# A scan over 16 states with TensorE's queue reordered: the sum taken three steps back and placed between the B and the C broadcast

**Profile.** How to read it: one execution, slowest core, us unless ns; L and a number is a source line. 1 busy time by engine, 2 the same in 40 slices (tenths; PEclk the granted TensorE clock), 3 DMA queues, 4 the chain that set the end, 5 groups by cost and what they waited for, 6 DMA issues and landing times. The chain is left out here.

```text
span 488.2 us, 9074 instructions
## 1 busy us (share of the span) xinstructions
PE 383.4 (79%) x2247; PEld 273.0 (56%) x2248; DVE 287.9 (59%) x819; ACT 262.2 (54%) x613; POOL 267.7 (55%) x265
## 2 busy tenths in 40 slices
PE   2989479999970799587777877777989499999930
PEld 2756479999960323132222322247657499899930
DVE  6668114444433697988988889868681134444423
ACT  5444126555640869677767677667433055555620
POOL 3478705544554004778788787840677435444534
PEclk9999969999995799799999999987689789999985
DMA  8612625777725000000000000000114626677717
GB/s 238 185 50 87 229 47 148 200 192 203 205 72 172 0 0 0 1 1 0 0 0 0 0 0 0 0 1 2 38 56 113 219 63 181 181 208 188 203 31 233
DMA packets 38909, 45.76 MB, mean 94 GB/s; under 512 B 6194, under 2 KB 23368, under 8 KB 38880
## 3 DMA queue, kind: packets, MB, share of 16 engines
q1 hardware_dynamic: 34192, 36.94, 27.4%
q0 software_dynamic: 4544, 8.47, 4.9%
q10 hardware_dynamic: 144, 0.00, 0.0%
HBM read 34.82 MB, written 11.49 MB: 95 GB/s over the span
## 5 line engine op out<-in xcount | busy, mean ns | idle before, releaser
L619 ACT ACTIVATE place<-bank,place 128x128 f32<-128x128 f32 x312 | 89.2, 369 | 93.8 <-PE bank L1175 93.8
L459 POOL DMA_INDIRECT back<-slot_y,slot_x x78 | 76.6, 982 | 95.9 <-DVE slot_y L919 80.0
L448 POOL DMA_INDIRECT slots<-rows,slot x64 | 66.1, 1034 | 49.8 <-DVE rows L847 31.8
L510 POOL TENSOR_TENSOR place<-place 128x512 f32<-128x512 f32 x64 | 79.9, 1270 | 15.1 <-DVE place L1046 14.8
L1190 PE MATMUL bank<-wproj,place 128*128 x624 | 85.1, 280 | 1.6 <-ACT place L619 0.9
L1175 PE MATMUL bank<-place 128*128 128x128 f32 x624 | 85.8, 283 | 0.0
L1046 DVE TENSOR_TENSOR_SCAN place<-bank,place 128x512 f32<-128x512 f32 x64 | 80.9, 1264 | 2.3
L1298 PE MATMUL bank<-place,ident 128*128 128x512 f32 x128 | 69.8, 629 | 13.9 <-POOL place L510 13.8
L1175 PEld LDWEIGHTS bank<-place 128*128 128x128 f32 x624 | 79.2, 199 | 0.1
L1190 PEld LDWEIGHTS bank<-wproj,place 128*128 128x128 f32 x624 | 77.4, 195 | 3.1 <-issue 2.7
L717 ACT ACTIVATE bank<-back_sb,a_neg 128x512 f32<-128x512 f32 x64 | 44.3, 692 | 30.6 <-DVE place L1046 29.3
(11 more groups left out here) (149 smaller groups left out, 470.1 us busy)
## 6 DMA issues: line engine op xcount, KB each, us to landing
place<-in_L_ffn_Wfc_b_dram SPq DMA_DIRECT2D x78, 258.0 KB, 3.3
slot_x<-slots SPq DMA_DIRECT2D x78, 65.0 KB, 2.2
back_sb<-back SPq DMA_DIRECT2D x8, 512.0 KB, 6.5
back<-slot_y,slot_x POOLq DMA_INDIRECT x78, 3.4
slots<-pad_rows SPq DMA_DIRECT2D x16, 65.0 KB, 1.9
xres<-_attn_hidden_states_dram SPq DMA_DIRECT2D x4, 256.0 KB, 4.0
slots<-rows,slot POOLq DMA_INDIRECT x64, 2.5
out_dram<-xres SPq DMA_DIRECT2D x4, 256.0 KB, 2.4
```

The costliest lines, as they stand in the source:

```text
L448: pool.indirect_dma_start(out=slots_dram[:, :], out_offset=bass.IndirectOffsetOnAxis(ap=slot[:, k, t:t + 1], axis=0), in_=rows[:, k, t, :] ...
L459: pool.indirect_dma_start(out=back_dram[:, :], out_offset=bass.IndirectOffsetOnAxis(ap=slot_x[:, r, ID:ID + 1].bitcast(I32), axis=0), in_= ...
L510: pool.tensor_tensor(seen[:, c, :], state[:, c, :], c_sb[:, c, :], ALU.mult).then_inc(seen_ok, 1)
L619: ins = nc.scalar.activation(slot_h[:, r % NEAR, h, :], bank[FC_BANK[r % NEAR]][:, h * P:(h + 1) * P], ACT.Gelu_apprx_tanh, bias=slot_w[:, ...
```

**Starting point.**

| | before |
|---|---|
| median of 3 runs | 489.99 us (488.22 to 491.66) |
| the profiled execution: its time | 489.93 us |
| the profiled execution: its span | 488.2 us |
| TensorE matmul busy | 383.4 us (79%) |
| VectorE busy | 287.9 us (59%) |
| GpSimd busy | 267.7 us (55%) |
| ScalarE busy | 262.2 us (54%) |
| mean granted TensorE clock | 0.915 of full speed |

**Task.**

```python
def _selective_scan(u, delta, A, Bm, Cm, Dp):      # d = 128, l = 2048, n = 16 states
    dA = jnp.exp(jnp.einsum('bdl,dn->lbdn', delta, A))
    dBu = jnp.einsum('bdl,bnl,bdl->lbdn', delta, Bm, u)
    Ct = jnp.transpose(Cm, (2, 0, 1))
    h0 = jnp.zeros(dA.shape[1:], dA.dtype)
    def step(h, inp):
        dA_t, dBu_t, C_t = inp
        h = dA_t * h + dBu_t
        return (h, jnp.einsum('bdn,bn->bd', h, C_t))
    _, ys = jax.lax.scan(step, h0, (dA, dBu, Ct))
    y = jnp.transpose(ys, (1, 2, 0))
    return y + u * Dp[None, :, None]
...
x = x + 0.5 * _L0_ffn_ref(_layernorm(x, axis=-1), ...)
x = x + _L0_attn_ref(_layernorm(x, axis=-1), ...)
x = x + 0.5 * _L0_ffn_ref(_layernorm(x, axis=-1), ...)
```

**Patch.**

`broadcast` is split into `broadcast_b` and `broadcast_c`, with the same waits for each as before. In step s, TensorE had: B of s+1, C of s+1, the sum of s-2. It now has: B of s+1, the sum of s-3, C of s+1. After the last step one more sum is left to be made, three in place of two.

```diff
-                def broadcast(n, c):
-
-                    s = n * NCH + c
+                def broadcast_b(n, c):
                     cs = slice(c * CH, (c + 1) * CH)
-                    if known(n) and n == 0 and c >= 2:
+                    first = known(n) and n == 0
+                    if first and c >= 2:
                         pe.wait_ge(parts_ok, c + 1)
                     if c:
                         pe.wait_ge(driven, n * (NCH - 1) + c)
-                    elif not known(n) or n:
+                    elif not first:
                         pe.wait_ge(b_copied, n)
-                    if known(n) and n == 0 and c < 2:
+                    if first and c < 2:
                         pe.wait_ge(parts_ok, c + 1)
                         pe.wait_ge(max_ok, c + 1)
                         pe.wait_ge(abs_ok, c + 1)
                     nc.tensor.matmul(bank[0][:, :], pick_of(n), parts[:, cs], start=True, stop=True).then_inc(b_ps, 1)
+
+                def broadcast_c(n, c):
+                    s = n * NCH + c
+                    cs = slice(c * CH, (c + 1) * CH)
                     if not known(s) or s >= 1:
                         pe.wait_ge(c_copied, s)
                     else:
...
                 def sums(n, c):
-                    for_b, for_sum = ahead(n, c, 1), ahead(n, c, -2)
-                    if for_b:
-                        broadcast(*for_b)
+                    after, for_sum = ahead(n, c, 1), ahead(n, c, -3)
+                    if after:
+                        broadcast_b(*after)
                     if for_sum:
                         add_state(*for_sum)
+                    if after:
+                        broadcast_c(*after)
 
 
                 pe.wait_ge(rest_ok, NCH)
                 pe.wait_ge(low_ok, NCH)
-                broadcast(0, 0)
+                broadcast_b(0, 0)
+                broadcast_c(0, 0)
                 scan_steps(pe, sums)
+                add_state(STATES - 1, NCH - 3)
                 add_state(STATES - 1, NCH - 2)
                 add_state(STATES - 1, NCH - 1)
```

**After the run.** The kernel now needs 3.2% less time.

| | before | after |
|---|---|---|
| median | 489.95 us (488.22 to 491.66, 4 runs) | 474.3 us (473.4 to 475.2, 4 runs) |
| the profiled execution: time, span | 489.93, 488.2 us | 474.81, 473.1 us |
| TensorE busy | 383.4 us (79%) | 382.9 us (81%) |
| VectorE busy | 287.9 us (59%) | 286.8 us (61%) |
| GpSimd busy | 267.7 us (55%) | 268.3 us (57%) |

The ratio is 0.9681, with a 95% interval of 0.9641 to 0.9721: 3.2% faster. The busy times are almost unchanged; only idle time went.

What follows compares the result with a forecast made beforehand. VectorE was taken to set the scan's pace, with GpSimd nearly a second limit. The terms summed as 490.0 - 13.0 (VectorE's wait for B) + 0.5 (GpSimd) = 477.5 us, with a range of 474.5 to 482.5 us.

Steps and rivals of the forecast that it cites:

- the size of the wait: In the scan, VectorE's wait for the B broadcast goes: 15 states times about 0.87 us, 13 us.
- The allowance for GpSimd: In the scan, GpSimd at about 6.7 us a state becomes nearly a second limit; 0.5 us is taken off the gain.
- The other side: In the scan, C behind a sum delays ScalarE's copy and the decay: 492 us; chance of slower by over 1%: 0.03.

**Why the prediction was right in its mechanism and 0.2 us outside its range.**

**The cause.** The forecast said that the kernel gains because the B broadcast of the next state's second chunk no longer queues behind TensorE's sum that waits for GpSimd's read-out, so VectorE loses its one wait per state. That is what happened: VectorE's wait for B in the scan fell from 13.6 to 0.6 us, a state from 7.66 to 6.68 us, and the kernel from 489.95 to 474.3 us (ratio 0.9681, 0.9641 to 0.9721). Three runs show this as the cause. With the sum moved one step back and the order B, C, sum kept, the kernel took 475.65 us with a state of 6.67 us. With the sum put between B and C but still taken two steps back, it took 501.39 us, slower than before. And with the order of before untouched but GpSimd's read-out cut to a quarter of its columns, a state took 6.83 us and the kernel 477.26 us, some 1.6 us of which is owed to a shorter stretch after the last scan (3.70 in place of 5.25 us). The age of the sum is what brings the gain. Its place between B and C is worth little or nothing once the sum is three back (475.65 against 474.3 us, within the noise), and costs time while it is two back. The forecast said that the change puts B ahead of the sum that waits, which is so, but not which of the two edits does it. B stood ahead of its own step's sum before as well; what stood in its way was the sum issued one step earlier, and taking the sum three steps back moves that one behind B.

**The step that failed: the size of the wait.** The forecast counted 15 states at 0.87 us, the idle time noted before VectorE's product, 13 us in all. In the traces a state got 0.98 us shorter, and the scan as a whole 14.5 us (1.7 in the first two states, 12.8 in the next thirteen). The start-to-start times show why. Before the change the scan ahead of the product is this row:

```profile
259.34 1.28 DVE L1046 TENSOR_TENSOR_SCAN place<-bank,place 128x512 f32<-128x512 f32 x1
```

From the scan's start to the product's start it was 261.49 - 259.34 = 2.15 us and is 254.99 - 253.79 = 1.20 us after the change, 0.95 us less, and from the product to the next scan 0.61 us became 0.57. The row gives that scan 1.28 us, but after the change the product that need not wait starts at 254.99, 0.08 us before the end of its scan (253.79 + 1.28 = 255.07). The idle time in brackets counts from the row's end, so it leaves this overlap out. 15 times 0.98 us is 14.7 us in place of 13. The Trainium skill, page "VectorE: DVE Perf Modes", section "The DRAIN you can't avoid", says that VectorE flushes its pipeline after every operation and that "A next op that is not held starts earlier". These rows agree, with 0.08 us of overlap between the scan and the product.

**The allowance for GpSimd was not needed.** The forecast took 0.5 us off the gain because GpSimd, with 6.24 us of work in a state and a wait of 0.45 us, looked like nearly a second limit. With the full change and the read-out cut to a quarter, GpSimd worked 3.04 us in a state and the state still took 6.68 us. GpSimd does not limit it. Its wait is for the copy of B, 0.45 us with the full read-outs and 1.26 us with the short ones, and holds nobody. With both corrections the sum is 490.0 - 14.7 = 475.3 us, inside the forecast's range of 474.5 to 482.5 us. The measured 474.3 us is 1.0 us below that. No further mechanism is shown for it; the interval of the ratio alone spans 472.4 to 476.3 us (489.95 times its ends), and a slow drain in some executions of the kernel before, told below, would add to it.

**The range.** It ran from 474.5 to 482.5 us, 5 us above the forecast of 477.5 us and 3 us below, and the idle time that the gain was sized by understated it. The lower side was too near.

**The other side** of the forecast was that C, queued behind the sum, would delay ScalarE's copy and with it the next decay, and end at 492 us. That did not come about. The sum ahead of C did wait for its read-out, but C followed 1.71 us after the start of the scan (253.79 to 255.50), where it had taken 1.95 us before the change (259.34 to 261.29), and ScalarE was idle for 0.29 us between its copy and its next decay. What does cost time is a sum put between B and C but taken two back: there the sum, C and the next B stand in a row and the usual state takes 7.87 us. The Trainium skill, page "PSUM — Partial Sum Buffer", section "Engine vs sequencer instructions", says that matmuls start and complete in program order; the rows here agree, with the B broadcast before the change at 261.07, behind the sum that had started at 260.11, though its bank was free from about 259.4.

**A part of the difference between the first two traces cannot be put down to the change.** Their stretch from the last scan to the first output row took 6.57 us before and 5.25 after, with a granted clock of 0.74 and 1.00. The kernel before, traced once more, took 5.26 us there at a clock of 1.00. So those 1.3 us are not a gain that every execution has. Whether the kernel before falls into the slow drain more often than the changed one is open: filling its idle time there with four extra matmuls gave 488.88 against 489.68 us, which is not clear of noise. The 1.1 us by which the changed kernel's scan started later are no cost of the change either, as that start lies between 199.8 and 202.0 us over the eight traces.

**What to carry to other kernels.**

Where an in-order engine serves a producer and an accumulator, ask of each wait at its queue's head how long ago its releaser was done, and take the work that nobody is waiting for from one step further back. Once that work is old enough, its place among its neighbours matters little; while it is not, each instruction put behind it pays for its wait. When the gain of removing a wait is read from a trace, take start to start across the pair of instructions, not the idle time in brackets, which leaves out the overlap that the next instruction gets once it need not wait. Trace the kernel before twice before a difference of a microsecond in an untouched stretch is explained.

**What the runs showed of the hardware that I had not expected.**

Where the sum stood between B and C but was taken two steps back, TensorE was idle for at least 1.41 us before one sum in every usual state. The granted clock there stayed at 1.00 in most states and fell in three of thirteen, to 0.61 and 0.53 over the two stretches of 2 us around one of these sums: the sum took 2.08 us in place of 1.13, at the lower of the two levels, 1.2 in place of 2.4 GHz, for most of its length. TensorE had worked 5.9 of 7.9 us in the states around them, and states with the same idle time of 1.41 us kept the full clock. After the full change TensorE worked 7.27 of 8 us and no such fall appears between 208.5 and 302.3 us (granted clock 1.00). The kernel before showed the same thing once: idle for about 1.9 us before its last sums in both of its traces, it had a clock of 0.74 in one and 1.00 in the other. What decides it is left open.
